# Splitting the squares of an expert stage between ScalarE and VectorE

## What was changed

ScalarE squares tiles 1 and 3 of each group, behind their relu; VectorE squares tiles 0 and 2. ScalarE waits for its own relu before it squares. TensorE waits for the semaphore of the engine that squared the tile.

```diff
@@ ScalarE, groups @@
                     for r in range(RING):
                         act.wait_ge(s_fc, RING * g + r + 1)
-                        if not known(g, 1):
-                            act.wait_ge(s_sq, RING * (g - 1) + r + 1)
+                        if not known(g, 1) and r % 2 == 0:
+                            act.wait_ge(s_sq, RING // 2 * (g - 1) + r // 2 + 1)
                         act.activation(relu[:, r, :], drive[:, r // 2, (r % 2) * HID:(r % 2 + 1) * HID], ACT.Relu
                                        ).then_inc(s_relu, 1)
+                        if r % 2:
+
+                            act.wait_ge(s_relu, RING * g + r + 1)
+                            if not known(g, 1):
+                                act.wait_ge(s_pj, 2 * (g - 1) + r // 2 + 1)
+                            apart(act)
+                            act.activation(act2[:, r, :], relu[:, r, :], ACT.Square).then_inc(s_asq, 1)
                     if not (last and n == 1):
                         transposed(g + 1, 1 - n)
@@ VectorE, groups @@
-                    for r in range(RING):
+                    for r in range(0, RING, 2):
                         dve.wait_ge(s_relu, RING * g + r + 1)
                         if not known(g, 1):
                             dve.wait_ge(s_pj, 2 * (g - 1) + r // 2 + 1)
@@ TensorE, groups @@
                     for r in range(RING):
-                        pe.wait_ge(s_sq, RING * g + r + 1)
+                        pe.wait_ge(s_asq if r % 2 else s_sq, RING // 2 * g + r // 2 + 1)
                         if r % 2 == 0 and not known(g, 1):
                             pe.wait_ge(s_gated, 2 * (g - 1) + r // 2 + 1)
```

More of the change, by code:

```diff
@@ L320, in adaln_block @@
         s_sxT, s_sxTsb, s_tw, s_fc = sem("s_sxT"), sem("s_sxTsb"), sem("s_tw"), sem("s_fc")
-        s_relu, s_sq, s_pj, s_ey = sem("s_relu"), sem("s_sq"), sem("s_pj"), sem("s_ey")
+        s_relu, s_sq, s_asq, s_pj, s_ey = sem("s_relu"), sem("s_sq"), sem("s_asq"), sem("s_pj"), sem("s_ey")
         s_eyout = [sem(f"s_eyout{n}") for n in range(4)]
```

## What the kernel has to compute

```python
logits = jnp.einsum('btd,ed->bte', x, router_w)
expert_ids = jnp.argmax(_softmax(logits), axis=-1)
mask = jax.nn.one_hot(expert_ids, E, dtype=x.dtype)
h = jnp.einsum('btd,edh->ebth', x, expert_fc)        # 128 -> 512
h = jnp.square(jax.nn.relu(h))
out_e = jnp.einsum('ebth,edh->ebtd', h, expert_proj)  # 512 -> 128
output = jnp.einsum('ebtd,bte->btd', out_e, mask)
x = x + gb * output
```

## Baseline

| | |
|---|---|
| median of 3 runs | 1057.31 us |
| profiled execution, its own time | 1061.31 us |
| its span | 1059.5 us |
| span share busy: PE, DVE, ACT, POOL | 70%, 89%, 60%, 64% |
| 980 to 1020 us busy of 40: PE, DVE, ACT | 39.52, 35.70, 15.22 us, granted clock 1.00 |
| squares L1152, 72 | 687 ns each, busy 46.4 us |
| relus L850, 72 | 598 ns each, busy 43.0 us |
| weight copies L1142, 72 | 702 ns each |
| longest wait of PE for a load of tokens after the first group | 1.59 us, before 935.49 us |

### Its profile

One profiled execution on the slowest core, in us unless ns is written; L12 is line 12 of the kernel. 1 busy time (PEld: TensorE's weight loads), 2 busy tenths in 40 slices (PEclk: granted clock), 3 DMA queues, 4 the chain that ended last, 5 costly groups with the idle time before them and its releaser, 6 DMA issues.

```text
span 1059.5 us, 25213 instructions
## 1 busy us (share of the span) xinstructions
PE 736.5 (70%) x9124; PEld 638.1 (60%) x9124; DVE 944.1 (89%) x1461; ACT 638.6 (60%) x877; POOL 677.2 (64%) x289
## 2 busy tenths in 40 slices
PE   3457576776867686777776867777656730899995
PEld 1155565565656565665666656666645630899995
DVE  2499999999999999999999999999999954688885
ACT  4778586777686578757775787577634320333431
POOL 1057666765886687669766866786588343256665
PEclk9669879987888798869788887888797865899998
DMA  2400230042124113511340133114201726444542
GB/s 66 161 3 19 82 106 21 3 160 66 44 67 154 46 51 75 161 50 40 89 152 28 53 124 104 36 48 160 66 24 38 223 84 197 118 132 130 138 135 63
DMA packets 79615, 93.17 MB, mean 88 GB/s; under 512 B 8145, under 2 KB 64801, under 8 KB 79521
## 3 DMA queue, kind: packets, MB, share of 16 engines
q1 hardware_dynamic: 73120, 74.44, 23.7%
q0 software_dynamic: 6400, 17.34, 4.5%
HBM read 66.79 MB, written 20.77 MB: 83 GB/s over the span
## 4 chain that ended last, share of the span: by engine, by line
DVE 56%; issue 15%; PE 14%; ACT 4%; DMA 3%; SPq 3%; DVEq 2%; POOL 2%; POOLq 0%; ACTq 0%
DVE h L1067 42%; PE y L1356 3%; PE drive L1417 3%; PE y L1430 3%; DVE stat L889 2%; DVE late_w L900 2%; DVE e_dt L913 2%; ACT decay L658 1%; DMA h<-mod_rows_d 1%; POOL sorted_d L547 1%; DMA decay<-sorted_d 1%; PE drive L1337 1%; DVE dt L918 1%; SPq L475 1%; DVE du_parts L935 1%
## 5 line engine op out<-in xcount | busy, mean ns | idle before, releaser
L597 POOL TENSOR_TENSOR h<-h,c_rep 128x2048 f32<-128x2048 f32 x125 | 510.6, 4085 | 267.3 <-DVE h L1067 85.6
L1067 DVE TENSOR_TENSOR_SCAN h<-decay,drive 128x512 f32<-128x512 f32 x512 | 580.3, 1198 | 11.5 <-PE drive L1337 9.7
L658 ACT ACTIVATE decay<-dt,a_neg 128x1024 f32<-128x1024 bf16 x256 | 279.1, 1143 | 77.7 <-DVE h L1067 77.5
L1356 PE MATMUL y<-ident_f,h 128*128 128x128 f32 x2048 | 319.5, 323 | 1.0 <-DVE h L1073 0.5
L1356 PEld LDWEIGHTS y<-ident_f,h 128*128 128x128 f32 x2048 | 295.7, 171 | 12.8 <-issue 5.7
L1337 PE MATMUL drive<-late_w,duT 64*128 64x64 bf16 x4096 | 109.3, 201 | 194.5 <-DVE h L1067 189.4
L1337 PEld LDWEIGHTS drive<-late_w,duT 64*128 64x128 bf16 x4096 | 81.8, 101 | 237.3 <-DVE h L1067 201.0
L619 POOL DMA_INDIRECT out<-h2T,ids x72 | 88.6, 1231 | 68.8 <-DVE h2T L1167 52.1
L850 ACT ACTIVATE u<-drive 128x512 f32<-128x512 f32 x72 | 43.0, 598 | 85.7 <-PE drive L1417 80.9
L547 POOL DMA_INDIRECT sorted_d<-h,slot_i x64 | 68.3, 1067 | 38.7 <-DMA h<-mod_rows_d 16.0
L1417 PE MATMUL drive<-decay,c_rep 128*128 128x128 f32 x576 | 70.1, 282 | 0.7 <-ACT decay L841 0.7
(11 more groups left out here) (149 smaller groups left out, 822.1 us busy)
## 6 DMA issues: line engine op xcount, KB each, us to landing
c_rep<-c_rows_d SPq DMA_DIRECT2D x64, 512.0 KB, 7.2
decay<-sorted_d SPq DMA_DIRECT2D x72, 128.0 KB
decay<-sorted_d SPq DMA_DIRECT2D x72, 64.5 KB
x_sb<-x_in SPq DMA_DIRECT2D x9, 512.0 KB, 4.0
x<-x_in SPq DMA_DIRECT2D x8, 512.0 KB, 6.1
h<-x SPq DMA_DIRECT2D x8, 512.0 KB, 3.9
h<-mod_rows_d SPq DMA_DIRECT2D x16, 256.0 KB, 12.0
late_w<-w_fc_in SPq DMA_DIRECT2D x8, 256.0 KB, 5.9
```

The costliest lines, as they stand in the source:

```text
L597: pool.tensor_tensor(hk, hk, c_rep[:, pair, :, :], ALU.mult).then_inc(s_hc, 1)
L658: last = act.activation(decay[:, DECAY_SLOT[k], s, :], dt[:, half, :], ACT.Exp, scale=a_neg[:, half, 2 * pair + s:2 * pair + s + 1])
L1067: last = dve.tensor_tensor_scan(h[:, k % H_RING, s, t0], decay[:, DECAY_SLOT[k], s, t0], pairs[:, :, s], 0.0, ALU.mult, ALU.add)
L1356: last = pe.matmul(y[:, b, q * P:(q + 1) * P], h[:, k % H_RING, s, t0:t0 + P], ident_f[:, :], start=first and q == 0, stop=final and q == ...
```

## Forecast, written ahead of the run

TensorE was taken to bound the expert stage, with only 4.1 us of waits for token loads to win. About 2 us of these were to go, from 1057.3 to 1055.3 us, range 1053.3 to 1057.6.

## On the chip

New time over old: 0.9960, so close to no change.

The kernel after took 1054.18 us (median of 9 runs, 1052.4 to 1056.18), the kernel before in the same rounds 1058.00 us (median of 9, 1056.93 to 1059.96). The ratio is 0.9960 with a 95% interval of 0.9949 to 0.9972: 4.2 us or 0.4% faster by the ratio, 3.8 us by the medians.

What follows compares the result with a forecast made beforehand.

Steps and rivals of the forecast that it cites:

- only 4.1 us of waits can be won: Expert stage, groups 0 to 16: second-layer matmuls 125.38 us apart, less 16 x 7.58, leaves 4.1 us of TensorE's token-load waits.
- What couples VectorE to TensorE are the loads in SyncE's queue: SyncE's queue: token loads stand behind others released by VectorE's last add, so earlier weight copies bring the loads sooner.
- the freed 1.25 us: VectorE, each group: loses two squares of four, about 1.25 of 2.50 us, not all won because of relu 2.
- The weight copies start some 0.4 us sooner: VectorE, each group: square ends near 975.3, weight copies can start near 975.7 instead of 976.08 us.
- ScalarE's turnaround between its relu and its own square: ScalarE, between relu 1 and its square: about 0.2 us, then a square of about 0.6 us.
- Of the 4.1 us about 2 are won: TensorE's token waits: those of a few tenths of a microsecond nearly vanish, the long one partly; about 2 us won.
- ScalarE's later square of tile 3 and copy of the tokens have time to spare: ScalarE, each group: both come later, but over a microsecond before TensorE needs them.
- The kernel would be slower if ScalarE's wait and square took well over a microsecond together: Slower case: relu 2, weight copies and loads come some 0.2 us later per group, time near 1060.5 us; slower's chance 0.05.

## Afterwards

### Why the prediction was right, and which term was mis-sized

The cause of the measured gain: VectorE, with two of its four squares a group gone, ends the last add of a group about half a microsecond sooner. This releases SyncE's serial queue sooner, the token loads behind it come in time, and TensorE stops waiting for them. TensorE's 16 groups took 122.03 us instead of 125.38 us in the profiles, the end of the stage behind them 21.8 instead of 22.7 us, and the kernel 1054.18 instead of 1058.00 us (ratio 0.9960, 0.9949 to 0.9972).

- *TensorE bounds the expert stage, and only 4.1 us of waits can be won.* Right for the groups. A group takes 7.58 us where nothing waits, so sixteen take 121.3 us. With the change 0.7 us of waits are left, and leaving squares 1 and 3 out altogether took groups 0 to 16 to 121.46 us, and the kernel to 1054.09 us: TensorE's own work is the floor there. But the bound left out the end of the stage. There GpSimd's last scatters follow VectorE's adds, and the time from group 16's second-layer matmuls to the end fell from 22.7 to 21.8 us. It was 21.8 to 21.9 us in every kernel with two squares a group on VectorE and 22.7 us in every one with four, so some 0.9 us of the gain lie outside the sum.
- *What couples VectorE to TensorE are the loads in SyncE's queue.* Right, and shown from both sides. In this queue SyncE waits for VectorE's last add, issues the loads of residuals and gates, reads the four row numbers of the next group, and issues its token loads. Reading the row numbers ahead of that wait, with SyncE's loop unrolled for it and all four squares on VectorE, gave a gain of the same size (1054.46 us against 1058.48, ratio 0.9966). One more read in that queue, in the changed kernel, took most of the gain away (1057.30 us, ratio 0.9994, 0.9982 to 1.0005).
- *Less than the freed 1.25 us is won, since VectorE's second square waits for a relu that ScalarE now starts later.* Right in kind: VectorE pauses 0.8 us there. With both squares put back on VectorE as idle work and ScalarE's squares kept, the time was that of before (1057.74 us, ratio 1.000).
- *The weight copies start some 0.4 us sooner.* Somewhat too small: it was 0.55 us (3.05 us after relu 1's start, not 3.60). The term that was off is ScalarE's turnaround between its relu and its own square, put at 0.2 us. In the trace of the kernel after relu 1 ends at 967.59 and the square starts at 967.62, 0.03 us later, and the next relu starts 0.10 us before the square has ended (968.15 against 968.25). The square took 0.63 us, as estimated. Of this the Trainium skill says, in "ScalarE: Activation LUTs", section "What ACT_TABLE_LOAD costs", that an activation of N elements with immediate scale and bias takes 186 ns + 0.833 N ns (an estimate of 612 ns for N = 512), and that back-to-back ones overlap by about 93 ns. The trace agrees within 20 ns: the relus took 592 ns on average, this square 630 ns, and the overlap was 100 ns.
- *Of the 4.1 us about 2 are won, since of the one long wait (1.59 us) only a part goes.* This is the step that was mis-sized: 3.35 us were won in the groups of the two profiles. The group with the long wait, 1.8 us over 7.58, was gone whole, and of the 2.3 us over in the other groups 0.7 us were left; no wait over 0.3 us is in the profile after. Why that load took 3.5 us to land in the one profile before, while others took about 2, isn't shown, and a wait seen once in one execution could not be split by reasoning. It need not come in every execution: the kernel with both squares put back was as slow as before, and its slowest group took 8.15 us, not 9.39. Without the long wait the groups of the two profiles differ by about 1.5 us, with it by 3.35 us; an estimate from the medians lies between, the 3.8 us less the 0.9 us at the end of the stage, which is 2.9 us.
- *ScalarE's later square of tile 3 and copy of the tokens have time to spare.* Right: in the profile after TensorE waits for ScalarE nowhere between group 0 and group 16.
- *The kernel would be slower if ScalarE's wait and square took well over a microsecond together.* They took 0.66 us, and it wasn't.

The mechanism was right, and the gain was about half of what came: 2.0 us against 3.8. That the forecast of 1055.3 us was only 1.1 us high is in part luck, since it started from 1057.31 us, the median of 3 runs, and the kernel before took 1058.00 us in 9. The greatest chance, 0.53, was given to a time within 0.2% of before; it was 0.4% faster, which had 0.42.

### What to carry to other kernels

An engine that is off the bounding one may still set its pace through a third, serial queue. Before moving arithmetic, follow the chain of waits from the bounding engine's idle time back, and ask what in it could simply be issued earlier: here reading four row numbers earlier in SyncE's queue, with its loop unrolled and no arithmetic moved, gave 0.34%, about the 0.40% of splitting the squares. And when the bounding engine is busy for 99% of a stage, what its start-to-start periods have over the least such period is all that a change elsewhere can bring in there (here 4.1 us); the end of the stage, where other engines finish the work, has to be counted by itself (here 0.9 us).

### What the runs showed of the hardware that had not been expected

Reading a number from SBUF into SyncE's registers is dear: in the kernel before, four such reads with what lies around them took 2.9 to 3.6 us a group (for example from 975.13, the end of the rest loads, to 978.52, the start of the token loads), more than the issue of four DMAs (1.9 to 2.0 us). Added to a queue that was nearly full, one read cost 3.0 us over 16 groups in the profiles, 0.2 us each.

An issue row of a load says nothing of its landing. The four issues at 978.52 us ended 1.87 us later, at 980.39, and the transposes that needed the tokens began at 982.21, released by the DMA. This is how the Trainium skill describes it in "Perfetto Trace Analysis", section "DMA Instruction — HWDGE (DVE, Sync)": the profiled window of such an instruction ends when the issuing engine is free, and the movement of the data is not in it; the trace agrees, with these 1.8 us between the two.
